# Last stretch's first ten tiles woven into the end of the third stretch, with two tables of tiles

### What is the reference?

```python
x = x + L1_attn(layernorm(x))            # causal, 16 heads, softmax with a temperature from the entropy
x = x + L1_xattn(layernorm(x), ctx)      # cross attention with a bias
# L1_ffn: rotary attention, then an expert layer with 8 experts, the best 2 of each token
h = rmsnorm(x, ln1_w)
q, k, v = split(h @ wqkv.T)              # 16 heads, 4 key heads, rotary, causal
x = x + attention(q, k, v) @ wo.T
h = rmsnorm(x, ln2_w).reshape(-1, 256)
probs = softmax(h @ gate_w.T)
topw, topi = top_k(probs, 2)             # weights normalised to sum 1
for e in range(8):
    g = silu(h @ w13[e, :512].T) * (h @ w13[e, 512:].T)
    out += (g @ w2[e].T) * wfull[:, e:e + 1]
return x + out
```

### Which lines change?

The table of tiles is worked out in two parts. The first part uses the counts after the third choice and holds ten tiles, each of them full; the second one, after the last choice, holds the other 29. The ten first tiles can so be read before the last two choices are made. The instructions of all tiles have times of their own and are emitted together with those of the third stretch, on each engine in the order of these times; the tiles begin at the time of the last group's output projection. The barrier between the stretches and their two separate sets of semaphores are gone. The tiles' PSUM banks change, since the third stretch still uses the last one: the down-projection and the turned hidden values have one bank each. The read-back buffer for the results now lies where the weights were.

```diff
@@ -48,6 +48,8 @@
 OWN = 2
 KEPT = NG - OWN
 IN_FIRST = 5
+EARLY_TILES = 10
+TILE = 5.82
 
...
@@ -1957,6 +1968,8 @@
             pe.wait_ge(*one.v_in.at(min(g + 3, NG - 1)))
             if g:
                 pe.wait_ge(*lg_in.at(g - 1))
+                if g == NG - 2:
+                    pe.wait_ge(*tables.cnt_in.at(0))
                 if g % 2 == 0 or g == NG - 1:
                     pe.wait_ge(*router.pr_in.at((g + 1) // 2 - 1))
             turn_rows(c, last, con, two.ao)
...
-        load_experts(0, EARLY)
+        tiles.load_sync(0, EARLY, tiles.up_loaded)
         for g in range(NG):
             keys_sync(g)
         sp.wait_ge(*mix.turned.at(2 * NG - 2))
-        load_experts(EARLY, upto_mix)
+        tiles.load_sync(EARLY, upto_mix, tiles.up_loaded)
         sp.wait_ge(*rot.turned.at(NG - 1))
-        load_experts(upto_mix, upto_rotary)
+        tiles.load_sync(upto_mix, upto_rotary, tiles.up_loaded)
+        for j in range(ND):
+            tiles.rows_sync(j, s_disp)
+        sp.wait_ge(*two.sc.at(NG - 1))
+        tiles.load_sync(upto_rotary, upto_keys, tiles.down_loaded)
         sp.wait_ge(*last.turned.at(2 * NG - 2))
-        load_experts(upto_rotary, EXPERTS)
-        for program, routing in ((tensor_program, routing_tensor), (vector_program, routing_vector),
-                                 (scalar_program, routing_scalar), (pool_program, routing_pool)):
-            emit(*[program(g) for g in range(NG)], *[routing(n) for n in range(len(CHOICES))])
-        pe.wait_ge(*router.pr_in.at(len(CHOICES) - 1))
-        pe.wait_ge(*meta.at(len(CHOICES) - 1))
-        pe.matmul(ps[:, TOP, 0:E1], con["ones_bf"], total, start=True, stop=True).then_inc(*counted.up())
-        v.wait_ge(*counted.at(0))
-        tables.work_out(c, ps[:, TOP, 0:E1])
-        for n in range(NTH):
-            pool.wait_ge(*s_disp[n].at(NROUND - 1))
-        v.wait_ge(*xadd.at(NG - 1))
-        finish_phase(c)
+        tiles.load_sync(upto_keys, EXPERTS, tiles.down_loaded)
+        for j in range(ND, NT1):
+            tiles.rows_sync(j, s_disp)
+        begin = AT_C["t5"][NG - 1] + 0.1
+        settled = [AT_C["wta"][pairs_of(n)[-1]] + 0.1 for n in (NROUND - 2, len(CHOICES) - 1)]
+
+        def tables_tensor():
+            for n, choice in enumerate((NROUND - 2, len(CHOICES) - 1)):
+                yield settled[n]
+                pe.wait_ge(*router.pr_in.at(choice))
+                pe.wait_ge(*meta.at(choice))
+                tables.count_tensor(c, con, total, TOP)
+
+        def tables_vector():
+            for n in range(2):
+                yield from tables.vector(c, settled[n], n == 1, TOP)
+
+        def whole(program, routing):
+            return [program(g) for g in range(NG)] + [routing(n) for n in range(len(CHOICES))]
+
+        emit(*whole(tensor_program, routing_tensor), tables_tensor(), tiles.tensor(begin, con, two.ao_in.at(NG - 1), two.v_in.at(NG - 1)))
+        emit(*whole(vector_program, routing_vector), tables_vector(), tiles.vector(begin))
+        emit(*whole(scalar_program, routing_scalar), tiles.scalar(begin))
+        emit(*whole(pool_program, routing_pool), tiles.pool(begin))
+        return xadd.at(NG - 1)
 
 
...
+    def count_tensor(self, c, con, total, bank):
...
+    def vector(self, c, at, rest, bank):
 
         v = c.nc.vector
         chain = lambda m: (m.then_inc(*c.dv.up()), v.wait_ge(*c.dv.now()))
         cmp = lambda a, b: self.cmp[:, 0:a * b].rearrange("p (a b) -> p a b", a=a)
+        cols = slice(EARLY_TILES, NT1) if rest else slice(0, EARLY_TILES)
+        n = cols.stop - cols.start
+        cnt, til, end, moved = (x[:, :] for x in (self.cnt, self.til, self.end, self.moved))
+        ej, sj, used = self.ej[:, cols], self.sj[:, cols], self.used[:, 0:E1]
+        k_row = self.rest_row[:, 0:n] if rest else self.k_row[:, 0:n]
+        yield at
+        v.wait_ge(*self.counted.at(int(rest)))
+        v.wait_ge(*c.dv.now())
+        v.tensor_scalar(cnt, c.ps[:, bank, 0:E1], 0.0 if rest else float(1 - P), None, ALU.add).then_inc(*self.cnt_in.up())
+        yield at + 1
+        v.wait_ge(*self.cnt_in.at(int(rest)))
         cv = cmp(E1, 16)
         chain(v.tensor_tensor(cv, cnt[:, :, None].to_broadcast([P, E1, 16]), self.k_tile[:, None, :].to_broadcast([P, E1, 16]), ALU.is_gt))
         chain(v.tensor_reduce(til, cv, AX, ALU.add))
+        yield at + 2
+        if rest:
+            v.wait_ge(*c.dv.now())
+            chain(v.tensor_tensor(til, til, used, ALU.subtract))
+        v.wait_ge(*c.dv.now())
         cv = cmp(E1, E1)
         chain(v.tensor_tensor(cv, til[:, None, :].to_broadcast([P, E1, E1]), self.k_upto.rearrange("p (a b) -> p a b", a=E1), ALU.mult))
         chain(v.tensor_reduce(end, cv, AX, ALU.add))
+        yield at + 3
+        v.wait_ge(*c.dv.now())
+        cv = cmp(n, E1)
+        chain(v.tensor_tensor(cv, end[:, None, :].to_broadcast([P, n, E1]), self.k_j[:, 0:n, None].to_broadcast([P, n, E1]), ALU.is_le))
         chain(v.tensor_reduce(ej, cv, AX, ALU.add))
+        yield at + 4
+        v.wait_ge(*c.dv.now())
+        by = til
+        if rest:
+            chain(v.tensor_tensor(moved, til, moved, ALU.subtract))
+            by = moved
+        chain(v.tensor_tensor(cv, cv, by[:, None, :].to_broadcast([P, n, E1]), ALU.mult))
         chain(v.tensor_reduce(sj, cv, AX, ALU.add))
+        yield at + 5
+        v.wait_ge(*c.dv.now())
+        chain(v.scalar_tensor_tensor(out=sj, in0=sj, scalar=-float(P), in1=k_row, op0=ALU.mult, op1=ALU.add))
+        v.tensor_scalar(self.wex[:, cols], ej, float(E1 - 1), None, ALU.min)
+        chain(v.scalar_tensor_tensor(out=self.row[:, cols], in0=ej, scalar=float(R1), in1=sj, op0=ALU.mult, op1=ALU.add))
         v.tensor_scalar(ej, ej, 1.0, None, ALU.add).then_inc(*self.row_in.up())
...
+class Tiles:
...
+    def load_sync(self, begin, end, done):
+        self.c.nc.sync.dma_start(self.big[:, begin:end], self.dram["wd"][:, begin:end]).then_inc(*done.up())
+
+    def rows_sync(self, j, dispatched):
+        sp = self.c.nc.sync
+        if j in (0, EARLY_TILES):
+            sp.wait_ge(*self.tables.row_in.at(int(j > 0)))
+            for x in dispatched:
+                sp.wait_ge(*x.at(NROUND - 1 if j else NROUND - 2))
+        if j >= ND:
+            sp.wait_ge(*self.turned.at(j - ND))
+            sp.wait_ge(*self.to_in.at(j - ND))
+        at = sp.value_load(self.tables.row[0:1, j:j + 1], min_val=0, max_val=XD_ROWS - P)
+        sp.dma_start(self.xd[:, j % ND, :], self.dram["xd"][bass.ds(at, P), :]).then_inc(*self.s_x[j % ND].up())
+
...
+    def tensor(self, at, con, banks_free, first_free):
+        c, pe, ps = self.c, self.c.nc.tensor, self.c.ps
+        xd, xt, g, gt, w13, w2 = self.xd, self.xt, self.g, self.gt, self.w13, self.w2
+        step = lambda j, part: at + 4.0 + TILE * j + part
+
+        def turn(j):
+            pe.wait_ge(*self.s_x[j % ND].at(j // ND))
             if j:
+                pe.wait_ge(*self.xt_in.at(j - 1))
+            else:
+                pe.wait_ge(*first_free)
             for k in range(KD):
...
         def expert(j):
+            if j in (0, EARLY_TILES):
+                pe.wait_ge(*self.tables.row_in.at(int(j > 0)))
+            return pe.value_load(self.tables.wex[0:1, j:j + 1], min_val=0, max_val=E1 - 1)
+
+        def up(j, e, half):
             b = 2 * (j % 2) + half
             if half == 0:
+                pe.wait_ge(*self.xt_in.at(j))
+                if j == 0:
+                    pe.wait_ge(*banks_free)
+                    pe.wait_ge(*self.up_loaded.at(0))
             if j >= 2:
+                pe.wait_ge(*(self.gs_in if half == 0 else self.g_in).at(j - 2))
             for k in range(KD):
...
+            r.then_inc(*self.hid.up())
+
+        def down(j, e):
+            pe.wait_ge(*self.gt_in.at(j))
+            if j:
+                pe.wait_ge(*self.yd_in.at(j - 1))
+            else:
+                pe.wait_ge(*self.down_loaded.at(0))
+            for f in range(MF1):
+                m = pe.matmul(ps[:, 4, 0:D], gt[:, j % 2, f, :], w2[:, bass.ds(e, 1), D * f:D * f + D], start=(f == 0), stop=(f == MF1 - 1))
+            m.then_inc(*self.down_mm.up())
+
+        yield at - 1.0
+        turn(0)
+        yield at
+        e = expert(0)
+        up(0, e, 0)
+        yield at + 1.8
+        up(0, e, 1)
+        yield at + 3.6
+        turn(1)
+        for j in range(NT1):
+            if j + 1 < NT1:
+                yield step(j, 0)
+                following = expert(j + 1)
+                up(j + 1, following, 0)
+            yield step(j, 1.7)
+            hidden(j)
+            if j + 1 < NT1:
+                yield step(j, 2.1)
+                up(j + 1, following, 1)
+            if j + 2 < NT1:
+                yield step(j, 3.8)
+                turn(j + 2)
+            yield step(j, 4.1)
+            down(j, e)
+            e = following
+
...
+    def pool(self, at):
+        for j in range(NT1):
+            yield at + 4.0 + TILE * j + 6.6
```

(229 more changed lines are left out.)

75 lines of the change are left out of this document (21 added, 54 removed).

### What did one profiled run look like?

The page is one execution under the profiler, slowest core; times in us unless marked ns, Lnnn a source line. Parts: engine busy times, 40 slices in busy tenths (PEclk is TensorE's granted clock), DMA queues, the critical chain, the costliest instruction groups (busy, mean ns, idle before and its releaser), DMA issues. The chain is left out here.

```text
span 1550.0 us, 22861 instructions
## 1 busy us (share of the span) xinstructions
PE 1319.2 (85%) x8350; PEld 991.2 (64%) x8389; DVE 790.0 (51%) x1781; ACT 687.1 (44%) x1252; POOL 516.0 (33%) x781
## 2 busy tenths in 40 slices
PE   5888888888999999895667989899898665999993
PEld 4667565756899999894334666566565443666662
DVE  3576776856111111112656788877775452333333
ACT  3455564644323322221447777687676341222220
POOL 1103131131100000004888887886783221111112
PEclk9999999998999999997779999999999887999997
DMA  8645180830677777722100001100002421111114
GB/s 316 268 117 154 35 235 7 229 97 9 228 271 267 263 262 270 291 100 80 34 1 4 26 20 32 42 5 18 31 16 105 168 96 51 43 41 42 45 34 167
DMA packets 67998, 175.19 MB, mean 113 GB/s; under 512 B 7864, under 2 KB 42562, under 8 KB 57776
## 3 DMA queue, kind: packets, MB, share of 16 engines
q1 hardware_dynamic: 53968, 144.92, 28.4%
q0 software_dynamic: 6480, 16.09, 3.1%
q10 hardware_dynamic: 7440, 12.71, 2.2%
HBM read 127.31 MB, written 48.07 MB: 113 GB/s over the span
## 5 line engine op out<-in xcount | busy, mean ns | idle before, releaser
L1104 ACT ACTIVATE b_ht<-ps,b_b 128x154 f32<-128x154 f32 x256 | 85.0, 386 | 203.2 <-PE ps L1071 186.4
L2210 PE MATMUL ps<-experts,d_xt 128*128 x312 | 149.4, 602 | 1.6 <-ACT d_xt L2196 1.6
L1071 PE MATMUL ps<-b_xet,ring 128*128 128x154 f32 x1024 | 144.0, 299 | 4.2 <-ACT b_ht L1104 4.2
L1119 DVE TENSOR_SCALAR b_yt<-ps,b_b 128x154 f32<-128x154 f32 x64 | 21.2, 374 | 244.8 <-PE ps L1084 244.8
L1071 PEld LDWEIGHTS ps<-b_xet,ring 128*128 128x128 f32 x1024 | 138.6, 193 | 4.3 <-issue 4.3
L1084 PE MATMUL ps<-b_ht,ring 128*128 128x154 f32 x1024 | 139.7, 294 | 0.4 <-DVE b_yt L1119 0.4
L1084 PEld LDWEIGHTS ps<-b_ht,ring 128*128 128x128 f32 x1024 | 136.3, 189 | 0.6 <-issue 0.6
L1433 DVE TENSOR_REDUCE c_mx<-ps 128x8 f32<-128x1024 f32 x64 | 77.8, 1216 | 63.4 <-PE ps L1380 63.1
L2180 POOL DMA_INDIRECT y<-d_yd,d_to x39 | 38.2, 979 | 207.8 <-DVE d_yd L2267 202.6
L1552 POOL MEMSET experts<- 128x480 f32 x2 | 1.0, 508 | 316.2 <-POOLq L1014 316.2
L1396 PE MATMUL ps<-cf,experts 128*128 128x128 f32 x512 | 72.7, 289 | 23.5 <-ACT experts L1466 12.9
(11 more groups left out here) (325 smaller groups left out, 2868.4 us busy)
## 6 DMA issues: line engine op xcount, KB each, us to landing
ring<-in_w SPq DMA_DIRECT2D x64, 1024.0 KB, 5.2
xd<-zero SPq DMA_DIRECT2D x6, 3120.0 KB
a_kp<-in_ctx_k SPq DMA_DIRECT2D x8, 1024.0 KB, 16.6
experts<-in_wd SPq DMA_DIRECT2D x1, 7424.0 KB
d_xd<-xd SPq DMA_DIRECT2D x39, 130.0 KB, 2.0
xe<-zero SPq DMA_DIRECT2D x1, 4928.0 KB, 28.8
b_xe<-xe SPq DMA_DIRECT2D x32, 154.0 KB
ye<-b_ye ACTq DMA_DIRECT2D x32, 154.0 KB
```

Source lines behind the costliest of these rows:

```text
L1071: r = pe.matmul(ps[:, b, CAP * (m % 2):CAP * (m % 2) + CAP], w1r[:, slot, k, P * m:P * m + P], xet[:, e % 2, k, :], start=(k == 0), stop=( ...
L1104: r = a.activation(ht[:, e % 2, m, :], ps[:, b, CAP * (m % 2):CAP * (m % 2) + CAP], ACT.Gelu, bias=b1[:, e, m:m + 1])
L2210: m = pe.matmul(ps[:, b, :], xt[:, j % 2, k, :], w13[:, bass.ds(e, 1), at:at + F1], start=(k == 0), stop=(k == KD - 1))
```

### What were the times without the change?

| | before |
|---|---|
| time, median of 3 runs | 1541.67 us (1537.98 to 1544.9) |
| the profiled execution's own time | 1551.77 us |
| its span | 1550.0 us |
| mean granted TensorE clock | 0.939 |
| TensorE (PE) busy | 1319.2 us, 85% |
| VectorE (DVE) busy | 790.0 us, 51% |
| ScalarE (ACT) busy | 687.1 us, 44% |
| GpSimd (POOL) busy | 516.0 us, 33% |

### What happened to the run time?

New time over old: 0.9869, so faster.

The changed kernel took 1520.44 us (median of 4 runs, 1515.61 to 1526.3) against 1540.33 us for the kernel before (median of 4, 1537.98 to 1544.9): ratio 0.9869, 95% interval 0.9823 to 0.9915. The profiled execution took 1523.02 us, its span 1521.2 us, at a mean granted clock of 0.947.

A forecast was written before the change was run, and what follows sets the result against it. Bound by a chain of dependences, not an engine: 33 us earlier start plus 2.9 us at full clock, less the last group's matmuls and 3 to 5 us of waits, leaves about 28 us: 1513 us, range 1505 to 1525.

The forecast's parts named there:

- the first up-projection starts 33 us earlier: Start of the last stretch on TensorE: first up-projection at about 1262.0 instead of 1295.1 us, 33 us earlier.
- full clock, less the last group's own matmuls: TensorE's first tiles: up-projection 2.9 us shorter; against it, output projection (about half of 3.56 us) and some 2 us more.
- waits of the in-order engines and the first table on VectorE: 3 to 5 us: Around the last group's chain: in-order engines waiting on it, and the first table on VectorE, cost another 3 to 5 us.
- The way to the other side: Ten early tiles: woven waits keep clock low, some 60 us longer, about 1570 us; chance slower by over 0.5%: 0.03.

### Why was the prediction right, and its gain about a quarter too large?

The prediction was 1513 us, about 28 us less than before. The kernel became 20 us faster by the medians (1520.44 against 1540.33 us, ratio 0.9869, 0.9823 to 0.9915), and 21.7 us by the traces, counted from the last mark that both programs reach in the same way, the copy of the sixth group's gate logits, to the end (343.64 us, the mean of two undisturbed traces of before, against 321.94).

**The main cause.** The kernel before could not start its last stretch until the last group's choice, the complete table of tiles, the last scatter and a barrier were through; TensorE was busy for 8.3 of the 33.8 us that lay between that group's first turn and the first up-projection in the first trace. The change lets the first ten tiles run on a table from the first three choices. The first up-projection, 33.6 us behind the last group's first turn (the transposition of its rows on TensorE) before, stood 1.1 us behind it after: these 32.5 us are the main cause of the gain. Two kernels took this gain apart. With the barrier gone, but all tiles behind the second table and the last scatter, the distance was 28.2 us; the time was still that of the kernel before (1541.83 against 1542.22 us), since this kernel also pays for the first table and at the end, as told below. With the early table used, but the tiles behind the last group's own chain up to the last count, the distance was 18.1 us and the time 1530.89 us. So of 32.5 us the barrier gave 5.3, not waiting for the complete table and the last scatter 10.1, and filling the waits of the last group's chain with tiles 17.1. The barrier's 5.3 can be read: in all three traces of before GpSimd's drain, an instruction of the barrier, began right behind the landing of the last scatter and took 5.28 us, and the barrier let go behind it.

**The step "the first up-projection starts 33 us earlier" held**: 32.5 us, counted from the last group's turn.

**The step "full clock, less the last group's own matmuls" held.** It put 2.9 us of gain against 3.8 us of cost, a net cost of 0.9 us. With the second table's count moved out of the way, the time from the first up-projection to the last down-projection was 230.5 us, 0.4 us more than before.

**The step that failed is the size of "waits of the in-order engines and the first table on VectorE: 3 to 5 us".** This term of the sum was too small: it was 7.7 us, in two parts.

- The first table cost 3.8 us alone. From the sixth group's gate logits to the last group's first turn it was 55.5 us in two traces of before, and 59.2 to 59.3 us in every trace of the change and its variants. The table's operations were put into VectorE's queue between the sum of the cross attention and the statistics of the layer behind it, and those of the last group were what the next part waited for. Almost all of it is there by the last group's next matmuls: they start 13.9 us behind those logits in all three traces of before and 17.6 us behind them in all five of the change. The last group's path was taken to have room there; in the trace it had none. No run moved the first table, so this is read from the order in the traces. VectorE's operations need not be all of it: TensorE stood 2.31 us before the first table's count, ahead of the last group's cross attention.
- The count for the second table cost 3.9 us. The count was placed where its input was not ready: a wait of 1.96 us. The down matmuls behind it, whose input VectorE had finished at 1276.42 (L2376, a copy of 0.69 us from 1275.73), started only at 1279.88, behind the count. After the wait the granted clock was 0.83 over ten microseconds, with eight down matmuls at 3.24 instead of 1.89 us. With that count a little later in the order, behind matmuls that were ready, the stretch between the first up- and the last down-projection was 3.95 us shorter, and the clock stayed at 1.00 (the kernel took 1517.41 us against 1523.34, with intervals that overlap).

That this wait lowered the clock, from the upper towards the lower of its two levels (2.4 and 1.2 GHz), is what the traces show side by side: the clock was 0.83 there in both traces of the changed kernel, and 1.00 in the one without the wait. The Trainium skill's page "TensorE: Matmul & The Clock Gate", section "What's actually happening", says that "the default state is throttled, and activity releases the throttle"; the trace agrees, 0.50 in the idle stretch of before and 1.00 where matmuls follow each other.

Part of why that count's input was late can be read in the changed kernel, in ScalarE's timeline and then in VectorE's:

```profile
1275.29 0.60 ACT L2344 ACTIVATE d_gs<-ps 128x512 f32<-128x512 f32 x1 [3.20 <-PE ps L2281]
1275.90 1.28 ACT L443 ACT_TABLE_LOAD   x1
1277.20 0.20 ACT L443 ACTIVATE c_gap<-c_gap 128x2 f32<-128x2 f32 x1
```

```profile
1277.43 0.17 DVE L463 TENSOR_SCALAR c_den<-c_gap 128x2 f32<-128x2 f32 x1 [0.63 <-ACT c_gap L443]
```

The last choice's exponential stands behind a tile's gate function and needs another function table, 1.28 us; VectorE stood 0.63 us for its result, so this is at most a third of the wait of 1.96 us. Before, no gate function stood there and the exponential followed its input at once. The page "ScalarE activation tables: per-element evaluation and per-set limits" of the Trainium skill, section "What a function is on this engine", gives 1283 ns for such a switch; the trace agrees. The order on ScalarE was not tried by itself.

**A term that the prediction lacked:** the time from the last down-projection to the end was 24.4 to 24.5 us in two undisturbed traces of before, and 26.8 to 27.2 us in all five of the change. Most of these 2.7 us more are GpSimd's drain. Its rows in the second trace of before, at its barriers (the last one ended the third stretch) and at the end of the program, and then at the end of the changed kernel, where that last barrier is gone (count, ns min/median/max, first and last start):

```profile
L1014 POOLq DRAIN  x3: 39/2678/5279, 393.0 to 1273.4; - x3
L2362 POOLq DRAIN  x1: 4891/4891/4891, 1529.8 to 1529.8; - x1
```

```profile
L2469 POOLq DRAIN  x1: 9789/9789/9789, 1511.2 to 1511.2; - x1
```

The drain at the end took 4.6 to 4.9 us in the three traces of before and 9.8 us in all five of the change, about what the last two drains of before took together. In the traces it grows with GpSimd's scatters since the drain before it: 2.68 us behind 32 of them, 4.6 to 4.9 behind 39, 5.28 behind 64, 9.8 behind 103; what it does in that time no run shows. So the barrier's drain was put off, not saved. It now ends last: the span ends 1.8 to 2.0 us behind ScalarE's last step, where before it was 0.2 us, which makes 1.6 to 1.8 of the 2.7 us. About 1 us more lies between the first and the last addition on VectorE (11.9 to 12.1 us in the two traces of before, 12.8 to 13.4 after). Why is open; the read-back buffer, which now lies where the weights were, is a candidate. No run tried either part.

Together: 32.5 less 3.8, less 4.3 between first up and last down (the 3.9 of the count and the 0.4 above), less 2.7 at the end, is 21.7 us.

**The way to the other side**, a clock at its lower level through all ten early tiles, which would have cost some 60 us, did not happen: among the tiles it fell once, for a part of ten microseconds.

### What carries over to other kernels?

When helper work (tables, counts) is put between the operations of a bare chain of dependences, it can delay the whole chain: here the first table cost 3.8 us. Look in the trace for what the last group waits for on each engine, and try the helper work behind it. Place an instruction whose input is not yet certain behind work that is ready; a wait of 2 us cost almost 4 here, and moving it gave them back. Taking a barrier away is worth little as long as the data behind it are still waited for: here 5 of 32 us, and of these 1.6 to 1.8 us came back at the end of the program, with GpSimd's drain.

### What was not expected?

Two executions of one program reached the same instruction 8 us apart (1194.5 and 1202.2 us in the kernel before), yet from there on traces of one kernel agreed within 0.2 us, with one exception of 3.4 us, and that was the trace that the prediction had been read from. A difference of a few microseconds is better read between marks that both programs share than from the ends of two traces, and the reference needs more than one trace for it.
